# A two-stage Toeplitz convolution on TensorE: x issued before the store of its channel, fp32r steps grouped, and a third piece in fp32r

### What does this kernel compute?

```python
k = jnp.einsum('ijk,imk->ijmk', hx, hy)[0]          # (256, 256, 64), from two filter networks
k = jnp.transpose(k, (2, 0, 1))
k_f = jnp.fft.rfft2(k, s=(512, 512)) / 512
u_f = jnp.fft.rfft2(x, s=(512, 512))                 # x: (4, 64, 256, 256) f32
y = jnp.fft.irfft2(u_f * k_f, s=(512, 512))[..., :256, :256]
out = y + x * bias[:, None, None]
```

### Which lines change?

SPLIT goes from 2 to 3, so that three of the eight pieces of stage 1 run as fp32r products and five as native float32. In stage 1 the loop over the two column halves (jc) moves inside each kind of step: hi and lo against t_hi for both halves, hi against t_lo for both halves, native steps for both halves last; the bank is started once instead of once for each half. On SyncE, x of channel c+4 is issued once stage 1 of channel c is done (z_product), right behind the filter matrices of that channel and ahead of the stores of channel c; x_side stays behind the stores. At the start, x of channels 0 and 1 is issued first, the first x_side transfers later, and the splits of x of channel 1 move ahead of the splits of the filters.

```diff
-SPLIT = 2
+SPLIT = 3
...
-            load_x(0, 0)
-            load_x(0, 1)
-            load_side(0, 0)
-            load_x(0, 2)
+            for q in range(4):
+                load_x(0, q)
...
             load_t_x(0, 0, t_first_landed)
+            load_t_x(0, 1, t_landed[1])
             sp.wait_ge(rows_stored[1], 32)
             load_t_y(0, 0)
-            load_t_x(0, 1, t_landed[1])
             load_t_y(0, 1)
-            load_x(0, 3)
-            load_side(0, 1)
             for c in range(2, TURN):
+                load_x(0, 2 * c)
+                load_side(0, 2 * c - 4)
+                load_x(0, 2 * c + 1)
+                load_side(0, 2 * c - 3)
                 load_t_x(0, c, t_landed[c])
                 load_t_y(0, c)
-                for q in (2 * c, 2 * c + 1):
-                    load_x(0, q)
-                for q in (2 * c - 2, 2 * c - 1):
-                    load_side(0, q)
-            for q in (PAIRS - 2, PAIRS - 1):
+            for q in range(PAIRS - 4, PAIRS):
                 load_side(0, q)
...
-                for q in range(PAIRS):
-                    c = q // 2
-                    if q % 2 == 0 and not last:
+                for c in range(TURN):
+                    if not last:
                         sp.wait_ge(t_split, TURN * i + c + 1)
+                        sp.wait_ge(z_product, TURN * i + c + 1)
                         sp.wait_ge(t_raw_done, TURN * i + c + 1)
                         load_t_x(i + 1, c, t_landed[c])
                         load_t_y(i + 1, c)
-                    sp.wait_ge(y_done, 2 * PAIRS * i + 2 * q + 6)
-                    store_y(i, q)
-                    if not last:
-                        load_x(i + 1, q)
-                        load_side(i + 1, q)
+                        load_x(i + 1, 2 * c)
+                        load_x(i + 1, 2 * c + 1)
+                    for q in (2 * c, 2 * c + 1):
+                        sp.wait_ge(y_done, 2 * PAIRS * i + 2 * q + 6)
+                        store_y(i, q)
+                        if not last:
+                            load_side(i + 1, q)
...
                 for jc in range(2):
                     for u in range(SPLIT):
-                        for_images(bank, jc, u, hi, t_hi[:, k, 0, :], 0, u == 0, False)
+                        for_images(bank, jc, u, hi, t_hi[:, k, 0, :], 0, jc == 0 and u == 0, False)
                         for_images(bank, jc, u, lo, t_hi[:, k, 0, :], 0, False, False)
-                    if first and jc == 0:
-                        pe.wait_ge(t_raw_done, 1)
+                if first:
+                    pe.wait_ge(first_split, 1)
+                for jc in range(2):
+                    for u in range(SPLIT):
+                        for_images(bank, jc, u, hi, t_lo[:, k, 0, :], 0, False, False)
+                if first:
+                    pe.wait_ge(t_raw_done, 1)
+                for jc in range(2):
                     for u in range(SPLIT, SUBS):
-                        for_images(bank, jc, u, raw, t_raw[:, k, :], -SPLIT * TILE, False, False)
-                    if first and jc == 0:
-                        pe.wait_ge(first_split, 1)
-                    for u in range(SPLIT):
-                        mm = for_images(bank, jc, u, hi, t_lo[:, k, 0, :], 0, False, u == SPLIT - 1)
+                        mm = for_images(bank, jc, u, raw, t_raw[:, k, :], -SPLIT * TILE, False, jc == 1 and u == SUBS - 1)
                 mm.then_inc(z_product, 1)
```

More of the change, by code:

```diff
@@ L345, in _ @@
             split_x(0, 0)
+            split_x(0, 1)
             act.wait_ge(t_first_landed, 16)
@@ L351, in _ @@
             split_t(0, 1)
-            split_x(0, 1)
             evacuate(0, 0, psy)
```

### Where does the old version spend its time?

The page is one execution under the profiler, slowest core; times in us unless marked ns, Lnnn a source line. Parts: engine busy times, 40 slices in busy tenths (PEclk is TensorE's granted clock), DMA queues, the critical chain, the costliest instruction groups (busy, mean ns, idle before and its releaser), DMA issues.

```text
span 679.4 us, 24965 instructions
## 1 busy us (share of the span) xinstructions
PE 591.8 (87%) x10439; PEld 506.4 (75%) x10439; DVE 412.9 (61%) x670; ACT 223.6 (33%) x456; POOL 0.2 (0%) x4
## 2 busy tenths in 40 slices
PE   8699889889889889889889898988889889889887
PEld 2588778778778778768768778878778778777776
DVE  4365665765665665755765765755755755755765
ACT  2333342333342342342342332332332332333331
POOL 0000000000000000000000000000000000000000
PEclk9799999999999999999999998999999999999999
DMA  5999999999999999999999999999999999999964
GB/s 175 282 321 316 353 338 327 339 332 327 352 338 327 336 341 315 340 346 310 347 340 311 348 334 329 334 316 328 347 352 313 353 325 333 344 328 330 346 242 187
DMA packets 74014, 219.10 MB, mean 322 GB/s; under 512 B 7696, under 2 KB 24848, under 8 KB 74000
## 3 DMA queue, kind: packets, MB, share of 16 engines
q1 hardware_dynamic: 74000, 218.89, 93.6%
HBM read 151.56 MB, written 67.31 MB: 322 GB/s over the span
## 4 chain that ended last, share of the span: by engine, by line
DMA 51%; DVE 13%; SPq 12%; issue 10%; PE 9%; ACT 3%; DVEq 1%
DMA x_raw<-x_dram 51%; DVE y_out L431 6%; PE psz L259 5%; DVE z_lo L419 5%; SPq L158 5%; SPq L153 4%; ACT x_hi L337 3%; SPq L148 2%; PE psy L295 1%; PE psy L297 1%; PE psy L296 1%; DVEq L430 1%; DVE x_lo L412 0%; PE psy L232 0%; DVE turns L385 0%
## 5 line engine op out<-in xcount | busy, mean ns | idle before, releaser
L259 PE MATMUL psz<-t_raw,x_raw 32*128 32x32 f32 (+5 forms) x6048 | 203.0, 279 | 0.0
L259 PEld LDWEIGHTS psz<-t_raw,x_raw 32*128 32x128 f32 x6048 | 201.9, 189 | 0.0
L412 DVE TENSOR_TENSOR x_lo<-x_raw,x_hi 128x512 fp32r<-128x512 f32 x64 | 44.3, 692 | 236.2 <-ACT x_hi L337 236.2
L431 DVE SCALAR_TENSOR_TENSOR y_out<-x_side,bias_bc,psy 128x512 f32<-128x512 f32 x256 | 173.9, 741 | 1.1 <-PE psy L297 1.0
L419 DVE TENSOR_TENSOR z_lo<-psz,z_hi 128x512 fp32r<-128x512 f32 x252 | 156.1, 682 | 8.0 <-ACT z_hi L343 8.0
L295 PE MATMUL psy<-z_hi,t_hi 128*128 128x512 f32 x384 | 156.7, 408 | 0.3 <-DVE y_out L431 0.3
L337 ACT CAST x_hi<-x_raw 128x512 fp32r<-128x512 f32 x64 | 39.7, 620 | 338.2 <-DMA x_raw<-x_dram 338.2
L296 PE MATMUL psy<-z_hi,t_lo 128*128 128x512 f32 x384 | 150.2, 391 | 0.0
L297 PE MATMUL psy<-z_lo,t_hi 128*128 128x512 f32 x384 | 149.6, 390 | 0.0
L259 PE MATMUL psz<-t_hi,x_hi 32*128 32x256 f32 x1008 | 72.4, 301 | 78.6 <-DVE z_lo L419 78.6
L343 ACT CAST z_hi<-psz 128x512 fp32r<-128x512 f32 x252 | 128.5, 595 | 11.6 <-PE psz L259 11.6
(11 more groups left out here) (34 smaller groups left out, 53.5 us busy)
## 6 DMA issues: line engine op xcount, KB each, us to landing
x_raw<-x_dram SPq DMA_DIRECT2D x128, 512.0 KB, 9.0
x_side<-x_turned_dram SPq DMA_DIRECT2D x128, 512.0 KB, 12.1
out_dram<-y_out SPq DMA_DIRECT2D x128, 512.0 KB, 10.5
t_stage<-filters_reversed SPq DMA_DIRECT2D x128, 128.0 KB
nets<-networks SPq DMA_DIRECT2D x2, 194.0 KB, 2.5
decay_sb<-decay SPq DMA_DIRECT2D x1, 128.0 KB, 3.0
filters_reversed<-grow SPq DMA_DIRECT2D x4, 32.0 KB, 1.9
filters_reversed<-idle SPq DMA_DIRECT2D x1, 64.0 KB, 2.8
```

The lines of the kernel that those rows point to most:

```text
L259: mm = pe.matmul(bank[:, g // 2, g % 2, jc, 0:n], x_part[rows, u, jc * P:jc * P + P], t_part[rows, at + TILE * u:S + at], start=start, sto ...
L412: nc.vector.tensor_tensor(x_lo[:, s, :, :], x_raw[:, k, 0:SPLIT, :], x_hi[:, s, :, :].bitcast(F32), ALU.subtract).then_inc(x_split, 1)
L431: nc.vector.scalar_tensor_tensor(out=y_out[:, q, h, :, :], in0=x_side[:, q, h, :, :], scalar=scale, in1=psy[:, s, h, :, :], op0=ALU.mult, ...
```

### How fast was the old version?

| | |
|---|---|
| median of 3 runs | 682.23 us (682.09 to 683.98) |
| the profiled execution: its own time | 681.43 us |
| the profiled execution: its span | 679.4 us |
| PE busy | 591.8 us (87%) |
| PE weight loads busy | 506.4 us (75%) |
| DVE busy | 412.9 us (61%) |
| ACT busy | 223.6 us (33%) |
| mean granted TensorE clock | 0.988 of full speed |
| moved by DMA | 219.10 MB, mean 322 GB/s |
| share of the 16 DMA engines' span | 93.6% |
| chain that ended last | DMA x_raw<-x_dram 51% of the span |

### What was predicted before the run?

The prediction took the DMA transfers to bind the kernel: 682.2 us less 13 us of regained DMA share, with added compute hidden and grouping counted as nothing, gave 669 us, range 648 to 684.

### What happened to the run time?

The edit saved 4.3% of the run time.

The changed kernel takes 653.65 us (median; 651.62 to 653.93) beside 682.16 us for the kernel before: a ratio of 0.9573, 95% interval 0.9545 to 0.9601, that is 28.5 us less.

The account below looks back on a forecast made before the run.

Parts of the forecast that it names:

- That the transfers set the pace before: Steady stretches: DMA engines 0.97 to 0.98 busy at 333 to 335 GB/s, while PE is busy 175 of 200 us.
- the missing 2 to 3%, 15 us: DMA share missing in the 625 us from 25 to 650; about 15 us if all of it came back.
- the term of 13 us: DMA transfers: of about 15 us of missing share, an estimated 13 us stays as gain.
- That x lands with more slack when it is issued ahead of the store: SyncE's queue: x issued before the same channel's store lands with more slack, and the queue is deeper when DMA would thin out.
- That x is issued a channel sooner: SyncE's order of issue: x of the next turn goes before the same channel's store, one channel sooner; no byte fewer moves.
- A gain of 13 us, with 626 us if the share is no ceiling: DMA: 13 us gained; about 626 us if 0.98 is no ceiling and PE's 78.6 us wait is freed, which was doubted.
- A longer tail with only stores, 2 us: End of the kernel: loads that end sooner leave a longer tail with only stores, so 13 of 15 us stays.
- PE pays 0.3 to 0.4 us a channel for the third fp32r piece: PE, each channel: 16 native instructions go at 33 ns, 24 fp32r ones come at 39 ns; about 0.3 to 0.4 us more.
- the grouping, which the prediction counted as nothing: Stage 1 on PE: grouping the steps of both column halves was counted as nothing.
- The added compute is hidden as long as transfers bind: PE and DVE: PE idles about 1.2 us for z_lo per channel, so the added compute is hidden while transfers bind.
- 0.35 us for x_lo: DVE, each channel: x_lo, 0.69 us before, grows by 0.35 us by size with the third piece.
- The strongest way to the other side, 689 us from exposed chains: DMA saturated, deeper queue gives nothing; 0.35 us for 20 or so channels adds 7 us: 689 us; chance of slower 0.16.

### Why was the prediction right in direction and less than half in size?

The cause of the 28.5 us: before the change, x of the next turn stood in SyncE's program behind the stores of its channel, the first of these stores waited for y_out, y_out waited in VectorE's program order for the x of two channels further on, and so the transfers ran in a loop with the compute, 20.4 us for two channels on average, in which SyncE waited for y_out (111.5 us in all, 68 times) instead of issuing. With the change it is 19.6 us, and SyncE waits 32.8 us, 14 times. With the order of issue changed alone the kernel took 651.3 us (ratio 0.955), the whole gain; with x left in the old order but nothing waiting for its landing, all bytes still moved, it took 644.0 us.

- *That the transfers set the pace before* was wrong, and it is the step that failed: a DMA share of 0.97 to 0.98 was taken for a load that was nearly at its limit, so that only the missing 2 to 3%, 15 us, could come back. The waits for x (338.2 us on ACT) and for z_lo behind x_lo (78.6 us on PE) were read as signs of this, not as parts of a round that also held SyncE; SyncE's own wait of 111.5 us had no term. The same bytes in the same order went at 353 instead of 333 to 334 GB/s, a gain of 6%, when compute didn't wait for x. With it failed the term of 13 us, which priced the missing share at an unchanged rate: in the changed kernel the share rose by only about 1%, but the rate over share rose by about 3%, from 341 to 343 GB/s to 353 to 354. Why busy engines moved more is open; the mean packet of 4 KB took 178 ns instead of 188. The Trainium skill, Perfetto Trace Analysis, section Identifying the Most-Contended Engine, says that the occupancy of the 16 DMA engines misleads and that the use of the HBM's bandwidth is to be looked at instead; the traces agree, since over 200 us a share of 0.97 stood beside 333 GB/s in the kernel before and 344 GB/s in the one with the order of issue changed alone.
- *That x lands with more slack when it is issued ahead of the store*: not borne out. ACT's wait for x fell from 338.2 to 104.8 us, but its wait for the filters, which it takes first, rose from 79.7 to 243.8 us, and in each of 46 steady channels x_hi still began as soon as x had landed, after the change as before. The compute still waits for x; what is gone is SyncE's wait for the compute. *That x is issued a channel sooner*: in SyncE's program, but hardly in time. In the steady channels the second half of x was issued 4.6 us after y_out of its channel began, before, and 4.3 us after, on average; and with SyncE made to wait for half of y_out ahead of x again, the changed kernel took 654.6 us, the same. What changed more is the way to landing: 12.1 us before and 11.2 after for the second half, which has two stores and an x_side fewer in front of it, and 8.5 and 5.9 us for the first half, with one store fewer. So the place in the queue counts, as far as these runs tell.
- *A gain of 13 us, with 626 us if the share is no ceiling*: the share was no ceiling, and yet 626 us didn't come. The bound lies between: with 99 us of PE work left out, the changed kernel still took 648.9 us (one run). In stretches of 200 us the kernels whose SyncE hardly waited moved 344 to 353 GB/s.
- *A longer tail with only stores, 2 us*: not seen. After the last load had landed, the kernel ran on for 20.4 us before and for 17.6 us after the change, by the two traces.
- *PE pays 0.3 to 0.4 us a channel for the third fp32r piece, from 33 ns for each of 16 native instructions and 39 for each of 24 fp32r ones*: too much. Stage 1 of a channel took 4.57 us before (305.26 to 309.83) and 4.50 us after (300.25 to 304.75). The 33 ns for a native instruction was a mean over pieces of unlike width. By the starts in the trace, four native instructions of the piece that went (192 columns, the widest) took 169 ns, so its 16 took 0.68 us; the three fp32r products of that piece took 97, 113 and 96 ns for four instructions each, so the 24 took 0.61 us. That is about the whole difference, and leaves next to nothing to the grouping, which the prediction counted as nothing.
- *The added compute is hidden as long as transfers bind*: this holds only with the new order. With the compute part alone the kernel became 1.7% slower by the ratio of the runs (medians 693.4 beside 683.8 us), because x_hi and x_lo lie on the loop and are 0.5 us longer: 20.8 instead of 20.4 us for two channels on average. The prediction had 0.35 us for x_lo, which grew by 0.27, and nothing for x_hi, which grew by 0.21. The strongest way to the other side, 689 us from exposed chains, was thus what the compute part does by itself.

What stays open: whether SyncE's issues (75% of the chain) would bind by themselves at a rate a little above 353 GB/s. The issue of one x_raw took 0.34 us before and 0.89 us after, which would fit a full queue that holds it back, but no run took that apart.

### What carries over to other kernels?

When the DMA share is high, look for a loop before calling it a limit: if the chain that ended last shows landing, compute, store and issue again in one round after the other, and SyncE waits for compute in each round, a reorder of the issue can still give several per cent. Put the loads that compute waits for in front of the stores that wait for compute, in a queue that works in program order. And price an added instruction by whether it lies on that loop, not by the idle time of its engine: 0.5 us on the loop cost 1.7%, though each engine was idle for more than that in each round.

### What did the runs show of the hardware?

- Sixteen DMA engines at a share of 0.97 moved 333 GB/s in one kernel and 344 GB/s in another with the same packets; the best stretches of 200 us went at 353 GB/s (share 0.99 and 1.00). A packet of 4 KB took 188 ns on average in the kernel before and 178 in the changed one, between 100 and 500 us, with a median of 159 in both: the share counts long packets as busy time.
- By the starts in the two traces, between 100 and 500 us, four native float32 instructions in the four row groups took about 111 ns together at 128 columns, 137 at 160 and 169 at 192; four fp32r ones of 192 columns took 96 to 113. A third piece in fp32r, with half as many instructions again, therefore cost PE no more than the native one of 192 columns.
- With a third of stage 2 left on PE, its busy share fell from 91% to 76% and the mean granted clock from 0.99 to 0.852 of full speed (between its two levels of 1.2 and 2.4 GHz), so part of the work left out was given back: the native steps of stage 1 took 178.7 us of busy time instead of 155.2.
